# Moving the gate mix, the decay product, the bonus product and half of g around y's transposes at the end of a recurrent layer's first turn

**Trace summary.** The page is one execution under the profiler, slowest core; times in us unless marked ns, Lnnn a source line. Parts: engine busy times, 40 slices in busy tenths (PEclk is TensorE's granted clock), DMA queues, the critical chain, the costliest instruction groups (busy, mean ns, idle before and its releaser), DMA issues. The chain is left out here.

```text
span 218.2 us, 4279 instructions
## 1 busy us (share of the span) xinstructions
PE 205.4 (94%) x1598; PEld 172.0 (79%) x1598; DVE 136.2 (62%) x330; ACT 83.3 (38%) x180; POOL 91.4 (42%) x97
## 2 busy tenths in 40 slices
PE   7889989898889999999999999999999999999991
PEld 5557866685669888957888999877988987989991
DVE  1299999956795775678638644454498242546532
ACT  2115878513257113321894342122613542014510
POOL 1055248698694233037423370503257442113631
PEclk9999999999999999999999999999999999999999
DMA  5999000000030000000000000001000100001101
GB/s 144 334 359 367 18 0 5 0 0 5 2 96 0 3 0 5 0 0 3 22 26 3 0 3 0 2 5 48 0 3 16 35 0 0 0 3 50 48 3 48
DMA packets 5860, 9.02 MB, mean 41 GB/s; under 512 B 1424, under 2 KB 4176, under 8 KB 5456
## 3 DMA queue, kind: packets, MB, share of 16 engines
q1 hardware_dynamic: 5296, 8.49, 11.0%
q10 hardware_dynamic: 544, 0.25, 0.5%
HBM read 7.70 MB, written 1.05 MB: 40 GB/s over the span
## 5 line engine op out<-in xcount | busy, mean ns | idle before, releaser
L434 POOL TENSOR_TENSOR kq<-kq,wdec 128x256 f32<-128x256 f32 x28 | 25.7, 919 | 51.4 <-PE even_pair L1292 27.1
L661 ACT ACTIVATE sg<-bank,wsu 128x256 f32<-128x256 f32 x32 | 15.2, 474 | 45.5 <-PE bank L1414 45.5
L1414 PE MATMUL bank<-xh_hi,wu_lo 128*128 128x256 f32 x64 | 20.2, 316 | 0.0
L838 DVE TENSOR_TENSOR rq<-rq,wdec 128x256 f32<-128x256 f32 x28 | 13.4, 478 | 10.2 <-PE odd_pair L1292 5.3
L1414 PE MATMUL bank<-xh_hi,wg_lo 128*128 128x256 f32 x64 | 18.7, 292 | 0.0
L1414 PE MATMUL bank<-xh_lo,wg_hi 128*128 128x256 f32 x64 | 18.1, 283 | 0.0
L1414 PE MATMUL bank<-xh_hi,wg_hi 128*128 128x256 f32 x64 | 18.1, 282 | 0.0
L1414 PE MATMUL bank<-xh_lo,wu_hi 128*128 128x256 f32 x64 | 18.1, 282 | 0.0
L1414 PE MATMUL bank<-xh_hi,wu_hi 128*128 128x256 f32 x64 | 18.0, 282 | 0.0
L812 DVE SCALAR_TENSOR_TENSOR mixed<-bank,vec,xx 128x256 f32<-128x256 f32 x29 | 12.6, 475 | 6.3 <-PE bank L1200 4.3
L1292 PE MATMUL even_pair<-rq,kq 64*128 64x64 f32 (+2 forms) x256 | 15.6, 260 | 0.8 <-issue 0.5
(11 more groups left out here) (175 smaller groups left out, 529.0 us busy)
## 6 DMA issues: line engine op xcount, KB each, us to landing
wdownT<-wdown_dram SPq DMA_DIRECT2D x1, 1024.0 KB, 7.1
wup<-wup_dram SPq DMA_DIRECT2D x1, 1024.0 KB, 9.9
wgate<-wgate_dram SPq DMA_DIRECT2D x1, 1024.0 KB, 11.7
xtok<-xtok_dram SPq DMA_DIRECT2D x4, 256.0 KB, 3.2
xT<-xT_dram SPq DMA_DIRECT2D x3, 257.0 KB, 3.8
out_dram<-wdownT SPq DMA_DIRECT2D x3, 256.0 KB, 2.2
const<-const_dram SPq DMA_DIRECT2D x1, 417.0 KB, 7.7
xT<-xT_dram SPq DMA_DIRECT2D x1, 256.0 KB, 3.9
```

What stands on the lines that cost most here:

```text
L434: nc.gpsimd.tensor_tensor(kk, kk, ww, ALU.mult).then_inc(k_scaled, 1)
L661: nc.scalar.activation(sg[:, it % 2], half(UG_BANK[it % 2], 1), ACT.Silu, scale=wsu[:, IT + it:IT + it + 1]).then_inc(silu_ready, 1)
L838: nc.vector.tensor_tensor(qq, qq, ww, ALU.mult).then_inc(q_scaled, 1)
L1414: last = nc.tensor.matmul(half(b, e), (wu, wg)[e][wp][:, c, it * P:(it + 1) * P], xh[xp][:, c], start=n % 6 == 0, stop=n % 6 == 5)
```

**Old kernel.**

- time, median of 3 runs: 219.75 us (219.72 to 220.29)
- the profiled execution's own time: 219.95 us
- its span, first to last instruction: 218.2 us
- granted TensorE clock, mean: 0.998 of full speed
- TensorE matmuls busy: 205.4 us (94%)
- VectorE busy: 136.2 us (62%)
- ScalarE busy: 83.3 us (38%)
- GpSimd busy: 91.4 us (42%)

**Reference program.**

```python
xxx = hidden + xx * time_maa_x                       # xx = shifted - hidden
z = tanh(xxx @ time_maa_w1)                          # 5 groups of 32
mw, mk, mv, mr, mg = z @ time_maa_w2                 # one mix for each of w, k, v, r, g
xw = hidden + xx * (time_maa_w + mw)                 # and xk, xv, xr, xg alike
r, k, v = xr @ W_r.T, xk @ W_k.T, xv @ W_v.T
g = silu(xg @ W_g.T)
w = exp(-exp(tanh(xw @ time_decay_w1) @ time_decay_w2 + time_decay))
# over time, per head:
out_t = r_t @ (u * kv + S);  S = kv + w_t * S        # kv = k_t v_t^T; u: the bonus
out = groupnorm(out) * ln_gamma + ln_beta
y = layernorm(x + (out * g) @ W_o.T)
# feed-forward
x = fwht(y * SU_ug) / 64
h = silu(x @ W_gate.T * s_gate) * (x @ W_up.T * s_up)
out = layernorm(y + fwht(h * SU_dp) / 64 @ W_down.T * s_down)
```

**Modification.** At the end of the first turn TensorE's second decay product of group 2 goes between the two halves of k, and the gate mix ahead of y's transposes. Behind the transposes come the bonus product of group 1, until now behind the rotation, and the first half of its g projection; the second half keeps its place behind level 0. ScalarE takes the first exponential of the decay ahead of the copy of k, in turn 1 the copy of the bonus ahead of the rotated x. VectorE does one mix of group 2 ahead of y's normalisation, and one split of the down weights inside level 0 of turn 1 in place of before the turn. The computation is the same.

```diff
@@ ScalarE: first_turn, turn
                 decay_tanh(2)
+                decay_exp(2)
                 k_out(2)
                 y_signed(1)
-                decay_exp(2)
                 decay(2)
 
             def turn(g):
+                bonus_out(g)
                 x_rotated(g)
-                bonus_out(g)
                 diagonal(g)
                 g_out(g)
@@ VectorE: first_turn, turn
                 moments1(0, halves(WO_BANK))
+                mix(2, 3)
                 norm1(0, halves(WO_BANK))
                 wdT_low(0)
-                mix(2, 3)
                 y_butterfly(1)
                 mix(2, 4)
-                wdT_low(2)
 
             def turn(g):
                 x_low(g)
                 for n in range(7):
-                    level(g, n, (lambda: swiglu(g, n - 1)) if n >= 1 else None)
+                    level(g, n, (lambda: swiglu(g, n - 1)) if n >= 1 else lambda: wdT_low(2))
@@ TensorE: first_turn, turn
                 dec1(2)
-                channels(2, "k", k_psum)
+                channels(2, "k", k_psum, 0, 1)
+                dec2(2)
+                channels(2, "k", k_psum, 1, CH)
+                mix_gate(2)
                 y_transpose(1)
-                mix_gate(2)
-                dec2(2)
+                diagonal(1)
+                channels(1, "g", g_psum, 0, 1)
 
             def turn(g):
                 rotate_x(g)
-                diagonal(g)
                 for n in range(7):
                     level(g, n)
                     if n == 0:
-                        channels(g, "g", g_psum)
+                        channels(g, "g", g_psum, 1, CH)
                     up_gate(g, n)
```

**Estimate beforehand.** ScalarE's chain to gT was taken to bound the second up group's start, and busy TensorE the rest. Of 1.4 us gained earlier, 0.65 us is kept: 219.75 - 0.65 = 219.1 us, range 218.5 to 219.7 us.

**After the run.** The edit hardly moved the run time (-0.46%).

| | before | changed |
|---|---|---|
| time, median of six runs each | 219.99 us | 218.89 us (218.73 to 219.03) |
| ratio | | 0.9954, 95% interval 0.9939 to 0.9968 |
| the profiled execution's own time | 219.95 us | 218.87 us |
| its span | 218.2 us | 217.0 us |
| TensorE matmuls busy | 205.4 us (94%) | 205.4 us (95%) |

The kernel is about 1.0 us faster (219.99 x 0.0046), at the same TensorE work. Run again later, beside the last experiment, the changed kernel took 219.17 us, ratio 0.9964 (0.9935 to 0.9992), so 0.8 us; the two intervals overlap. Ratios leave disturbed executions out, and without them the kernel before took 219.99 us in the median on the chip of the first four experiments and 219.94 us on that of the last two, while the medians printed here hold all executions.

What follows compares the result with a forecast made beforehand.

Steps and rivals of the forecast that it cites:

- The gate mix and the decay product fill the wait for y: TensorE before y's transposes: some 1.3 us of work nearly fills the 1.33 us wait; transposes start at about 60.57 us.
- The bonus product and half of g fill the wait for yu: TensorE between transposes and rotation: bonus product (0.9 us) and half of g's 1.64 us fill the 0.25 us wait.
- The rotation 0.3 us later: TensorE's rotation of x starts near 63.0 us instead of 62.68 us; the up products start 1.4 us earlier, at 65.8 us.
- The way to a slower kernel: Rotation delayed 1 us or more, gT at 70.2 us, late lower half of x: 220.1 us; slower had chance 0.08.
- gT as before: ScalarE's chain: the bonus copy's move saves the 0.3 us the rotation loses, so gT is ready at 69.2 to 69.3 us.
- The forecast gain of 0.65 us: TensorE's second up and gate group starts at 69.3 us in place of 69.95 us.
- A new wait caps the gain: Level 1 ends near 68.5 us; TensorE waits 0.7 us for gT before the second up group, keeping 0.65 of 1.4 us.
- nothing behind the second up group takes the gain away: From that group on TensorE has no wait over 0.4 us for another engine, so the 0.65 us carries to the end.

Runs made afterwards that it cites:

- the last experiment: The changed kernel with only VectorE's order put back as before: 219.13 us in the median, ratio 0.9956 to the kernel before.
- the first four experiments: The changed kernel with, one at a time: bonus product and half of g back (ratio 0.9995), gate mix back (1.0022), bonus copy back (0.9966), g in another bank (0.9935).
- the last two: The changed kernel with VectorE's order put back (219.13 us, ratio 0.9956), and the changed kernel itself once more (219.17 us, ratio 0.9964).
- its three variants that keep both waits filled: The changed kernel with the bonus copy back (219.44 us), with g in another bank (218.52 us), or with VectorE's order back (219.13 us).

**Why the prediction was right, and which term of it was too small.**

**The cause.** The kernel became about 1.0 us faster (ratio 0.9954, interval 0.9939 to 0.9968) because TensorE's two waits at the end of the first turn, 1.33 us for y and 0.25 us for yu, were both filled with matmuls that had until now stood behind y's transposes or behind the rotation. Without these waits the first up product starts 1.60 us earlier; this start and all below are counted from VectorE's product og, which lies ahead of the change. The second group of up and gate products starts only 0.92 us earlier, since it now waits 0.63 us for gT, which ScalarE makes from the PSUM bank that this group overwrites, and the last normalisation of the output comes 0.94 us earlier. Of the 0.92 us, 0.31 us hang on ScalarE's part of the change, which takes the copy of the bonus ahead of the rotated x and so out of the chain to gT.

**The gate mix and the decay product fill the wait for y.** Right. y does not depend on them, and the transposes start 0.06 us later, as forecast, without a wait. The reason given for the 0.06 us, that VectorE does one more mix ahead of y, does not hold: y starts 5.61 us behind og in both kernels, as the mix fills the time in which VectorE had waited 0.83 us for rs, the factor of the normalisation from GpSimd, and with the mix back behind y the transposes start no earlier (6.73 us against 6.72). The matmuls moved ahead of the transposes now set their start. With only the gate mix put back behind the transposes, a wait of 0.50 us for y came back, the bonus product started 0.66 us later, and the executions without a drop of the clock took 219.8 us, 0.6 us more than the changed kernel.

**The bonus product and half of g fill the wait for yu.** Right, and this half is as necessary as the first. With these two put back behind the rotation, and with them the copy of the bonus, while the other moves were kept, the kernel was no faster than before (ratio 0.9995, interval 0.9947 to 1.0042; none of twelve executions under 219.8 us, where the changed kernel took at most 219.53 us in 17 of 18): TensorE waited 1.48 us for yu, and the rotation started 8.85 us behind og against 8.83 us in the kernel before. From y to the rotation the chain runs over the transposes, ScalarE and VectorE, and what TensorE does ahead of it does not shorten it. The gain comes from work taken out of the stretch behind the rotation.

**The rotation 0.3 us later.** Half the size: it came 0.14 us later (8.97 against 8.83), as transposes, bonus product and half of g took 2.25 us together where the forecast allowed 2.4 us. For the same reason the first up product came 1.6 us earlier and not 1.4 us. The way to a slower kernel that the prediction named, a rotation 1 us or more late, did not come about. The rotation's result was read on ScalarE no later at all, 10.03 us behind og against 10.06 us. In the kernel before, the last exponential of the decay ran on ScalarE from 63.38 us for 0.63 us, and the rotated x followed it at 63.91 us; in the changed kernel the exponential is done by 62.02 us and ScalarE, after the short copy of the bonus, stands idle for 1.57 us until the rotation is through. The exponentials' move was not run by itself.

**gT as before.** Wrong, and this is the mis-sized term. The prediction set the bonus copy's 0.3 us off against the rotation's 0.3 us and kept gT at 69.2 to 69.3 us. The copy was worth what was said, 0.31 us in the start of the diagonals when it alone was put back. But there was next to nothing to set it off against, and a second gain had been left out. In the kernel before the copy started 0.45 us behind the start of the rotated x's second half, just as the bonus product, made behind the rotation, was through; with the bonus product ahead and only the copy put back it started 0.26 us behind. That is worth the other 0.15 us (11.04 against 10.89 for the diagonals). So the diagonals start 0.46 us earlier (10.58 against 11.04) and gT is ready 0.47 us earlier: 68.54 us, 14.93 us behind og, against 69.25 us and 15.40 us. Against this, the second up group starts 0.25 us after gT's end, where 0.05 us had been assumed. The forecast gain of 0.65 us becomes 0.65 + 0.47 - 0.20 = 0.92 us.

**A new wait caps the gain.** Right, and shown twice. With g of group 1 in a PSUM bank that the second up group does not use, this group started 0.71 us earlier, the last normalisation came 0.63 us earlier, and the kernel took 218.52 us against 219.17 us of the changed kernel on another chip (ratios to the kernel before 0.9935 and 0.9964). With VectorE's order put back, the first up product came 0.28 us later, but the second up group started at the same 15.19 us, and the time stayed at 219.13 us. VectorE's part of the change was worth nothing that these runs can show. That nothing behind the second up group takes the gain away is right too: 0.92 us there, 0.94 us at the last normalisation.

**The time.** 219.1 us was forecast and 218.89 us measured, inside the range of 218.5 to 219.7 us. Against the kernel before, the gain was 1.0 us in the first comparison, 0.8 us in the later one and 0.94 us between the two traces, where 0.65 us was forecast.

**What to carry to other kernels.**

When a chain crosses several engines, follow it to the last wait before the work that bounds the stage. Here filling only the first wait made the next one grow from 0.25 to 1.48 us and gained nothing that was measured; filling both gained 1.0 us.

Before a gain is carried to the end, look for the buffer that the earlier work overwrites. Here the bank from which ScalarE reads g held 0.7 us of the gain back, and giving g another bank released it.

When two shifts are set against each other, take each from the row that really ends the wait, and look at what else a moved piece of work was holding up: here the bonus product also held up its own copy. An engine's start can be held by its own earlier instruction, here an exponential, and then a slightly later input costs it nothing.

**What the runs showed of the hardware.**

The granted clock of TensorE fell to half behind a short stop. With the bonus product and half of g put back, it was 1.00 from 62 to 64 us, 0.84 from 64 to 66, 0.50 from 66 to 68 and 0.81 from 68 to 70 us; 1.00 and 0.50 are the levels of 2.4 and 1.2 GHz, and the values between are means over a stretch. Ahead of this TensorE had waited 1.48 us for yu. With the gate mix put back, the clock was 0.58 from 62 to 64 us and 0.56 from 64 to 66 us, though the wait for y was only 0.50 us; around it lay a gate mix on 32 rows, transposes, and a bonus product of two columns a matmul. There four matmuls of g took 2.01 us in place of 1.11 us. The Trainium skill, "TensorE: Matmul & The Clock Gate", Part 1, says of this clock that "the default state is throttled, and activity releases the throttle". The traces agree in so far as it fell behind thin work and a wait, and came back at 1.00 under dense matmuls.

The drop is not in every execution of the same kernel: five of twelve with the gate mix put back had a mean granted clock of 0.999 or more, the others 0.987 to 0.992. In the profiles of the kernel before and of the changed kernel the clock was 1.00 throughout this stretch, so the drop is no part of the 0.94 us between these two traces. What decides whether it comes was not tried. Of the kernel before, 10 of 35 executions on one chip and 8 of 23 on another had a mean granted clock of 0.977 and took 224.4 us or more; of the changed kernel and its three variants that keep both waits filled, none of 54 was below 0.994. No trace of such an execution was taken, so where the clock fell in it, and whether the filled waits keep it from falling, stays open.
